# DLRM tower: dot products two samples at a time, low parts and the first table in halves, a new order of the TensorE program

## The diff under test

The dot products take two samples in one matmul (64 columns of weights, 54 of data), and one tile now fills all four banks in which two tiles stood before; `xT` gets two zero columns for each sample, and the samples are reordered on the host. High and low parts are made in halves, low halves between the chunks' one-hot rows; the first table is loaded in halves on two queues. The warming matmuls at the start are replaced by some after the first spread of ids and some between the first two tiles. In the TensorE program the ids of group p + 1, not p + 2, are spread behind the look-up of group p, and the transposes, layers and tiles stand in a new order; ScalarE's and VectorE's programs follow it in the tiles.

```diff
-    RING = 8
+    RING = 7
...
-    UNITS_AFTER = [[], [0], [1, 2], [3], [4, 5], [6, 7]]
+    UNITS_AFTER = [[], [0], [1, 2], [3], [4, 5], []]
...
-        denseT = sb("denseT", [P, 2, P])
+        denseT = sb("denseT", [P, TILES, P])
         vecs = sb("vecs", [P, 2, len(COLD), D])
-        xT = sb("xT", [P, B, SLOTS])
+        xT = sb("xT", [P, B, QUAD])
...
-        def ps_h2(t, o):
-            return ps_big[:, 2 * (t % 2) + o, 0:P]
-
-        def ps_y(t):
-            return ps_big[0:1, 2 * (t % 2), P:2 * P]
+        def ps_h2(o):
+            return ps_m[o][:, 2, :]
+
+        ps_y = ps_m[1][0:1, 3, :]
...
-        def gram_columns(t, j, columns, c_rows):
+        def gram_columns(j, columns, c_rows):
             first, step = columns
-            own = ps_big[QUAD * j:QUAD * j + c_rows, 2 * (t % 2):2 * (t % 2) + 2, :]
-            own = own.rearrange("p a (q n) -> p n (a q)", n=QUAD)
-            a = first - COL0
+            own = ps_big[QUAD * j:QUAD * j + c_rows, :, :].rearrange("p a (q n) -> p n (a q)", n=2 * QUAD)
+            a = j % 2 * COLS + first - COL0
             return own[:, a:a + (CHUNKS - 1) * step + 1:step, :]
...
+        def load_first(queue, half):
+            n = PC[0] // 2
+            rows = tables[HOT_GROUPS[0][0]].rearrange("(p c) d -> p c d", c=PC[0])
+            for a, e in ((0, SPLIT), (SPLIT, RP)):
+                queue.dma_start(raw[0][a:e, 0, half * n:half * n + n], rows[a:e, half * n:half * n + n]
+                                ).then_inc(first_in[half], 16)
...
-            sp.dma_start(idx[:, 0, :], ids_v[:, 0, :]).then_inc(idx_first, 16)
-            sp.dma_start(idx[:, 1:, :], ids_v[:, 1:, :]).then_inc(idx_rest, 16)
+            sp.dma_start(idx[:, 0, :], ids[:, 0, :]).then_inc(idx_first, 16)
+            load_first(sp, 1)
+            sp.dma_start(idx[:, 1:, :], ids[:, 1:, :]).then_inc(idx_rest, 16)
             load_tables(sp, 1)
-            sp.dma_start(dense_s[:, :, :], dense_v).then_inc(dense_in, 16)
+            sp.dma_start(dense_s[:, :, :], dense[:, :, :]).then_inc(dense_in, 16)
             for p in range(2, NG):
                 load_tables(sp, p)
-            sp.wait_ge(lo_ready, TABLES_TO[2])
+            sp.wait_ge(lo_ready, 2 * TABLES_TO[2])
...
-                    if part == 0:
-                        pe.wait_ge(hi_ready, 1)
-                    else:
-                        pe.wait_ge(lo_ready, 1)
                     for c in range(n):
+                        if c % (n // 2) == 0:
+                            pe.wait_ge(hi_ready if part == 0 else lo_ready, c // (n // 2) + 1)
...
-                        pe.wait_ge(hi_ready, TABLES_TO[p])
-                        pe.wait_ge(lo_ready, TABLES_TO[p])
+                        pe.wait_ge(hi_ready, 2 * TABLES_TO[p])
+                        pe.wait_ge(lo_ready, 2 * TABLES_TO[p])
...
                 if t == 0:
+                    pe.wait_ge(xT_padded, 1)
                     pe.wait_ge(group_moved, NG - 1)
                     pe.wait_ge(last_moved, 1)
-                elif t == 1:
-                    pe.wait_ge(group_moved, NG)
                 else:
-                    pe.wait_ge(y_copied, t - 1)
+                    pe.wait_ge(gram_dve, t)
+                    pe.wait_ge(gram_act, t)
                 for q in range(QUAD):
-                    bank, at = 2 * (t % 2) + q // 16, QUAD * (q % 16)
-                    for j in range(4):
-                        b = P * t + QUAD * j + q
-                        last = nc.tensor.matmul(ps_big[QUAD * j:QUAD * j + SLOTS, bank, at:at + COLS], xT[:, b, :],
-                                                xT[:, b, COL0:COL0 + COLS], start=True, stop=True,
-                                                tile_position=(0, QUAD * j))
+                    if t == 0 and q == QUAD // 2:
+                        pe.wait_ge(group_moved, NG)
+                    bank, at = q // 8, 2 * QUAD * (q % 8)
+                    for k in range(2):
+                        b = P * t + 64 * k + 2 * q
+                        last = nc.tensor.matmul(ps_big[64 * k:64 * k + 64, bank, at:at + 2 * COLS],
+                                                xT[:, b:b + 2, :].rearrange("p s n -> p (s n)"),
+                                                xT[:, b:b + 2, COL0:COL0 + COLS], start=True, stop=True,
+                                                tile_position=(0, 64 * k))
                 last.then_inc(dots, 1)
...
-                dense_x = denseT[:, t % 2, :]
+                dense_x = denseT[:, t, :]
                 for o in range(OC1):
                     if o >= 2:
                         pe.wait_ge(h1_act if o % 2 else h1_dve, 2 * t + 1)
+                    elif o == 1:
+                        wait(pe, y_copied, t)
...
-                for c in range(OC1):
-                    pe.wait_ge(h1_act if c % 2 else h1_dve, 2 * t + c // 2 + 1)
-                    for o in range(OC2):
-                        last = nc.tensor.matmul(ps_h2(t, o), w2s[:, c, bass.ts(o, P)], h1[:, c, :],
-                                                start=(c == 0), stop=(c == OC1 - 1))
-                        if c == OC1 - 1:
-                            last.then_inc(h2_sums[o], 1)
+                for o in range(OC2):
+                    for c in range(OC1):
+                        if o == 0 and c % 2 == 0:
+                            pe.wait_ge(h1_dve, 2 * t + 2)
+                        if o == 0 and c % 2 == 1:
+                            pe.wait_ge(h1_act, 2 * t + c // 2 + 1)
+                        last = nc.tensor.matmul(ps_h2(o), w2s[:, c, bass.ts(o, P)], h1[:, c, :], start=(c == 0),
+                                                stop=(c == OC1 - 1))
+                    last.then_inc(h2_sums[o], 1)
...
-            def warm():
-                pe.wait_ge(still_ready, 1)
-                x = still[:]
-                for i in range(WARM):
-                    nc.tensor.matmul(ps_t[1][:, i % 4, :], x, x, start=True, stop=True)
-
-            warm()
+            def stay_warm(where, n):
+                for i in range(n):
+                    nc.tensor.matmul(where[:, i % 2, :], still[:], still[:], start=True, stop=True)
+
             pe.wait_ge(ident_ready, 1)
-            for p in range(NG):
-                if p == 0:
-                    spread_ids(0)
-                    spread_ids(1)
-                    look_up_first()
-                else:
-                    look_up(p)
-                if p + 2 < NG:
-                    spread_ids(p + 2)
+            pe.wait_ge(still_ready, 1)
+            spread_ids(0)
+            stay_warm(ps_t[1], 8)
+            look_up_first()
+            spread_ids(1)
+            for p in range(1, NG):
+                look_up(p)
+                if p + 1 < NG:
+                    spread_ids(p + 1)
                 for s in UNITS_AFTER[p]:
                     transpose_unit(s)
             dot_products(0)
+            transpose_unit(6)
+            transpose_unit(7)
+            transpose_unit(8)
+            stay_warm(ps_m[0], 8)
             dot_products(1)
             layer1(0)
             layer2(0)
-            for s in range(8, 12):
+            for s in range(9, 12):
                 transpose_unit(s)
             layer3(0)
             dot_products(2)
             layer1(1)
             layer2(1)
-            transpose_unit(12)
-            transpose_unit(13)
+            for s in range(12, 16):
+                transpose_unit(s)
             layer3(1)
+            dot_products(3)
             layer1(2)
-            transpose_unit(14)
-            transpose_unit(15)
             layer2(2)
-            dot_products(3)
             layer3(2)
...
-            def take_lo(p):
-                for i in range(len(HOT_GROUPS[p])):
-                    j = TABLES_TO[p] - len(HOT_GROUPS[p]) + i
-                    dve.wait_ge(hi_ready, j + 1)
-                    nc.vector.tensor_tensor(part_all(lo, p, i), raw[p][:, i], part_all(hi, p, i).bitcast(fp32),
-                                            ALU.subtract).then_inc(lo_ready, 1)
+            def take_lo(p, i, half):
+                j = TABLES_TO[p] - len(HOT_GROUPS[p]) + i
+                n = PC[p] // 2
+                cs = slice(half * n, half * n + n)
+                dve.wait_ge(hi_ready, 2 * j + half + 1)
+                nc.vector.tensor_tensor(part_all(lo, p, i)[:, cs], raw[p][:, i, cs],
+                                        part_all(hi, p, i)[:, cs].bitcast(fp32), ALU.subtract).then_inc(lo_ready, 1)
...
+            nc.vector.memset(xT[:, :, SLOTS:], 0.0).then_inc(xT_padded, 1)
...
-            take_lo(0)
+            take_lo(0, 0, 0)
+            take_lo(0, 0, 1)
             for p in range(1, NG):
-                for c in range(PC[p] // 2):
+                build(p, 0)
+                for c in range(1, 5):
+                    take_lo(p, (c - 1) // 2, (c - 1) % 2)
                     build(p, c)
-                take_lo(p)
-                for c in range(PC[p] // 2, PC[p]):
```

(121 more changed lines are left out.)

## The program it belongs to

```python
all_vecs = jnp.concatenate([dense_proj[:, None, :], sparse_embs], axis=1)
n = all_vecs.shape[1]
interactions = jnp.einsum('bnd,bmd->bnm', all_vecs, all_vecs)
rows, cols = np.triu_indices(n, k=1)
z = jnp.concatenate([dense_proj, interactions[:, rows, cols]], axis=1)
...
h = jnp.concatenate([z, r_dense_proj], axis=1)     # 607 columns
h = jnp.maximum(h @ W_top1 + b_top1, 0.0)          # 512
h = jnp.maximum(h @ W_top2 + b_top2, 0.0)          # 256
y = h @ W_top3
```

## The kernel as it stood

| What | Value |
|---|---|
| time, median of 3 runs | 136.53 us (135.6 to 136.71) |
| the profiled execution: its time, its span | 136.05 us, 134.2 us |
| busy: TensorE (PE), VectorE (DVE), ScalarE (ACT) | 110.2 us, 74.7 us, 55.8 us |
| chain that ended last | PE 71%, DVE 13%, issue 10%, ACT 5% |
| matmuls of the look-ups (L328) | 168 in groups 1 to 5, 66.0 us busy |
| matmuls of the dot products (L366) | 1024, 13.1 us busy |

### Its profile

The page is one execution under the profiler, slowest core; times in us unless marked ns, Lnnn a source line. Parts: engine busy times, 40 slices in busy tenths (PEclk is TensorE's granted clock), DMA queues, the critical chain, the costliest instruction groups (busy, mean ns, idle before and its releaser), DMA issues.

```text
span 134.2 us, 3570 instructions
## 1 busy us (share of the span) xinstructions
PE 110.2 (82%) x1555; PEld 93.8 (70%) x1555; DVE 74.7 (56%) x153; ACT 55.8 (42%) x125; POOL 69.4 (52%) x68
## 2 busy tenths in 40 slices
PE   6929989999999999999546899654599999334993
PEld 6807758788786887888435899444599799214991
DVE  2089999999889989900066348312148413085111
ACT  3076086195691956005165327602026522083011
POOL 3779787888887788887777787750000000000000
PEclk9997799999999999999985569999559999955599
DMA  2999999999992111211221221220000000000000
GB/s 35 283 240 250 265 272 255 264 261 215 375 252 48 49 32 44 59 33 45 64 66 44 64 59 40 57 62 6 5 0 0 0 0 5 5 0 5 0 0 1
DMA packets 6757, 12.62 MB, mean 94 GB/s; under 512 B 2987, under 2 KB 4011, under 8 KB 6614
## 3 DMA queue, kind: packets, MB, share of 16 engines
q1 hardware_dynamic: 4646, 7.80, 23.1%
q0 software_dynamic: 1920, 3.94, 11.6%
q10 hardware_dynamic: 176, 0.66, 1.5%
HBM read 12.39 MB, written 0.00 MB: 92 GB/s over the span
## 4 chain that ended last, share of the span: by engine, by line
PE 71%; DVE 13%; issue 10%; ACT 5%; DVEq 0%
PE ps_big L328 29%; PE ps_m L384 15%; PE ps_big L366 10%; DVE one_hot L468 5%; PE ps_m L382 5%; PE ps_t L348 4%; PE ps_t L410 4%; ACT table_mem L231 3%; DVE lo L474 3%; PE ps_big L394 3%; PE ps_m L297 2%; DVE table_mem L224 2%; DVE table_mem L231 2%; PE ps_big L402 1%; ACT table_mem L628 1%
## 5 line engine op out<-in xcount | busy, mean ns | idle before, releaser
L283 POOL DMA_INDIRECT vecs<-in_tbl,idx x60 | 68.5, 1142 | 19.2 <-issue 17.7
L468 DVE TENSOR_SCALAR one_hot<-ids_b,row_no 125x1024 fp32r<-125x1024 f32 (+1 forms) x52 | 33.7, 699 | 6.3 <-ACT ids_b L601 4.4
L328 PE MATMUL ps_big<-one_hot,hi 125*128 125x512 f32 x84 | 33.2, 395 | 0.8 <-DVE lo L474 0.6
L328 PE MATMUL ps_big<-one_hot,lo 125*128 125x512 f32 x84 | 32.8, 390 | 0.0
L384 PE MATMUL ps_m<-table_mem 128*128 128x128 f32 x128 | 22.4, 333 | 1.9 <-issue 1.9
L384 PEld LDWEIGHTS ps_m<-table_mem 128*128 128x128 f32 x128 | 21.1, 249 | 2.1 <-issue 2.1
L224 DVE COPY table_mem<-ps_big 30x128 f32<-30x128 f32 x32 | 9.0, 283 | 23.9 <-PE ps_big L366 23.4
L366 PE MATMUL ps_big<-xT 128*30 128x27 f32 x1024 | 13.1, 200 | 9.9 <-issue 8.9
L366 PEld LDWEIGHTS ps_big<-xT 128*30 128x30 f32 x1024 | 11.4, 115 | 11.8 <-issue 10.5
L328 PEld LDWEIGHTS ps_big<-one_hot,hi 125*128 125x128 f32 x84 | 15.8, 188 | 4.6 <-issue 1.4
L328 PEld LDWEIGHTS ps_big<-one_hot,lo 125*128 125x128 f32 x84 | 15.8, 188 | 3.2
(11 more groups left out here) (40 smaller groups left out, 85.6 us busy)
## 6 DMA issues: line engine op xcount, KB each, us to landing
table_mem<-in_tbl SPq DMA_DIRECT2D x8, 448.0 KB
table_mem<-in_tbl SPq DMA_DIRECT2D x2, 560.0 KB
table_mem<-in_w_pairs SPq DMA_DIRECT2D x1, 1024.0 KB, 12.7
vecs<-in_tbl,idx POOLq DMA_INDIRECT x60, 3.3
table_mem<-in_tbl ACTq DMA_DIRECT2D x1, 560.0 KB
table_mem<-in_W_top SPq DMA_DIRECT2D x2, 256.0 KB, 9.1
table_mem<-in_W_top SPq DMA_DIRECT2D x1, 512.0 KB, 12.1
table_mem<-in_tbl SPq DMA_DIRECT2D x8, 52.0 KB
```

What stands on the lines that cost most here:

```text
L283: nc.gpsimd.indirect_dma_start(vecs[:, t % 2, COLD.index(f), :], None, tables[f], bass.IndirectOffsetOnAxis(ap=idx[:, t, f:f + 1].bitcast( ...
L328: last = nc.tensor.matmul(ps_big[:, 2 * (p % 2) + i, :], part_of(part, p, i, c), hot[:, i, :], start=(c == 0 and part is hi), stop=(c == P ...
L468: nc.vector.tensor_scalar(dst, src, row, None, ALU.is_equal).then_inc(one_hot_ready, 1)
```

## A guess before measuring

The prediction took TensorE to bound the kernel from 18 to 62 us, through look-ups following one another. Its terms summed as 136.5 + 22 + 11 + 1 - 8, about 162 us, with 150 to 172 as the range.

## Timing with the edit

The kernel now needs 23.2% more time.

The changed kernel takes 166.47 us (median of 10 runs, 165.47 to 167.88) against 135.58 us of the kernel before in the same measurement: a ratio of 1.232, 95% interval 1.225 to 1.239. The profiled execution spans 165.2 us, 31.0 us more than the 134.2 us of before.

A forecast was written before the change was run, and what follows sets the result against it.

The forecast's parts named there:

- The gaps: Between the five look-ups: spread, move, one-hot rows and low parts make about 7.0 us, each of four gaps adding about 5.6: +22.
- The clock: In the five look-ups: gaps leave 4 to 5 us at half speed in each, about 2.2 us each: +11 us.
- The start: Before the look-ups: three microseconds gained without waiting for warming matmuls, but the second spread follows the first look-up: about +1.
- The tiles: In the tiles: fewer, larger dot products, layer 1 at a better clock, fewer copies, against a bank wait: estimated -8 us.
- better clock: In the tiles: layer 1 follows dot products directly and so runs at a better clock; part of the -8 us, unpriced alone.
- The rival way: At the look-ups: an overlooked path prepares groups ahead, no gap or clock loss, 128 us; faster by over 1% given 0.05.

## Afterwards

### Why the prediction was right

The main cause: the ids of look-up group p + 1 were spread behind look-up p instead of those of p + 2. Nothing of a group could then be prepared while TensorE looked up the one before, and the TensorE clock fell in each of the holes. With only that order undone, the changed kernel took 126.15 us instead of 166.47; with only that order changed, the kernel before took 169.98 us, 1.248 times its own time. All four terms of the forecast lay on the fast side, so their misses added up: +26 us were forecast, and 135.58 us became 166.47.

- **The gaps, forecast +22 us.** One-hot rows (VectorE's comparison of the ids with the row numbers) wait for the moved ids, and ScalarE's rounding of the table is written behind the same move. Summing spread, move, four one-hot rows and the low parts gave about 7.0 us for a gap. They are 7.3 to 7.6 us, and the four gaps grew by 24.8 us. The sum missed two small things: the low parts in halves with the rows between them took 5.3 to 5.7 us where the whole ones were put at 5.07; and two of the four gaps ended not on VectorE but on ScalarE, which had to round the table (2.07 us), move the results of an older look-up in two copies and then a transposed unit before a transpose of 1.09 us could go. The chain of the changed kernel shows it:

```profile
48.20 0.59 ACT ids_b L622
48.79 2.07 ACT hi L600 x4
50.86 0.95 ACT xT L607
51.82 0.90 ACT xT L614
52.71 0.28 ACT denseT L629
52.99 0.46 ACT xT L212
53.45 0.14 issue
53.58 1.09 PE ps_t L352 x4
54.67 9.51 PE ps_big L332 x32
```

- **The clock, forecast +11 us.** The last tile of the kernel before had shown it: a stretch with TensorE mostly idle, then 6 us at half clock. The forecast carried that to five look-ups, 2.2 us each. Measured: +11.7 us, with the first 5 us at 0.50 in both look-ups that were cut into stretches. With multiplications of zeros in the gaps every look-up ran at 1.00 and the five shrank from 50.5 to 39.1 us, the gaps the same in sum. The Trainium skill, on the page "TensorE: Matmul & The Clock Gate", section "HAM oscillation — how this bites in real kernels", describes a kernel in which every tile waits for its data and then starts at the throttled clock again; the traces here agree, with waits on other engines' work in the place of DMA, at 2.3 us a look-up.
- **The start, forecast +1 us.** The first builds did begin 2.7 us earlier (4.59 us against 7.33), as the ids no longer waited for the warming matmuls, but the next group's spread stood behind the first look-up and gave it back: +1.9 us. With the early spread put back, the first pair's look-up begins at 15.34 us, 2.7 us ahead of the kernel before.
- **The tiles, forecast -8 us.** Measured -7.3, but the forecast gave one sum for parts of which it priced only the dot products, and that it landed so near is in part luck. Read from the two traces, the parts are: dot products -6.7, layer 1 -9.1, a new wait +9.2, all the rest -0.7.

The dot products took 12.3 us for the first two tiles, then 5.3 and 4.9, and now 3.9 to 4.0 a tile, 15.7 in all: 1.7 us a tile, where 1 was forecast. The saving is not in the matmuls, which are busy for longer than before; it is in the holes between them. The two lines of the profiles (count, then busy us and mean ns, then the engine's idle time before them and what ended most of it):

```profile
L366 PE MATMUL ps_big<-xT 128*30 128x27 f32 x1024 | 13.1, 200 | 9.9 <-issue 8.9
...
L372 PE MATMUL ps_big<-xT 128*64 128x54 f32 x512 | 15.8, 219 | 1.1 <-ACT xT L609 0.6
```

In 8.9 us of the kernel before TensorE stood between dot products without waiting for anything that the profile shows; with half as many matmuls these holes are gone. What made them stays open. The clock alone doesn't explain the gain: the dot products of the third tile ran at 1.00 before as well, and took 5.3 us with a hole of 2.2.

Layer 1 took 6.9, 9.1, 4.7 and 7.1 us before, at mean clocks of 0.66, 0.63, 1.00 and 0.65, and takes 4.6 to 4.7 us a tile now, at 1.00. The second of them before, over most of its length:

```profile
94.00:100.00 6.00, 4.53 (x21) 4.53 (x22) 1.85 (x7) 0.54 (x3) 0.00 (x0) 0.50 0.01 3
```

The forecast's "better clock" is borne out there: over all the tiles the mean rose from 0.81 to 0.97. Against it stands the wait of 9.2 us between tile 0 and tile 1, which now share all four banks; its last 3.4 us are multiplications of zeros that the change itself put there. What the tiles take without these was not tried.

The rival way, that the groups are prepared ahead on some path and 128 us is left, did not happen; 126.15 us is what the other parts of the change give once the order is undone.

### What to carry to other kernels

Where engines run programs in order, moving one small instruction (0.66 us of spreading ids) behind a long one can undo the overlap of two engines: ask of every hand-off how many stages ahead it is issued, and what on the other engines can't begin before it. A gap of some 7 us on TensorE cost twice here, as time and as the slow clock behind it, so price both from a stretch of the trace that shows such a gap. A change of many parts can hide a gain of 7% behind one misplaced line; the table of start, gaps, work and rest finds it in the two traces.

### What was not expected of the hardware

The clock did not fall at once in a gap: the means over gaps of about 7 us were 0.88 in the changed kernel and 0.67 in the kernel before with the late spread, and a whole 5 us at 0.50 lay in the look-up behind, so more of the slow time fell on work than on the wait. And matmuls of zeros whose result nobody reads, 36 in a gap of 7 us, kept the clock at 1.00 through three of the four gaps; in the fourth, of 8.6 us, the mean was 0.80.
